# A token tower on one core: the prologue's x, second softmax and n turned on TensorE instead of by DMA

**Trace summary.** The page is one execution under the profiler, slowest core; times in us unless marked ns, Lnnn a source line. Parts: engine busy times, 40 slices in busy tenths (PEclk is TensorE's granted clock), DMA queues, the critical chain, the costliest instruction groups (busy, mean ns, idle before and its releaser), DMA issues.

```text
span 1768.3 us, 28691 instructions
## 1 busy us (share of the span) xinstructions
PE 1724.7 (98%) x7898; PEld 787.9 (45%) x7898; DVE 1237.2 (70%) x2940; ACT 913.2 (52%) x1771; POOL 981.3 (55%) x874
## 2 busy tenths in 40 slices
PE   7889999999999999999999999999999999999996
PEld 3334444444444444444444444444444444444442
DVE  4767667777776777767777777777777677776553
ACT  2345555455555545555554565555455454545532
POOL 3345556556565655656565555655555556555532
PEclk8889999999999999999999999999999999999998
DMA  6233544454344444444444444444534444544423
GB/s 193 66 71 78 114 105 112 105 119 100 84 117 105 111 106 113 93 99 116 104 110 113 93 102 107 112 104 110 121 78 109 107 110 104 117 102 90 90 65 91
DMA packets 537061, 183.17 MB, mean 104 GB/s; under 512 B 494656, under 2 KB 511552, under 8 KB 537024
## 3 DMA queue, kind: packets, MB, share of 16 engines
q1 hardware_dynamic: 532928, 174.34, 42.7%
q0 software_dynamic: 4096, 8.40, 2.1%
HBM read 23.21 MB, written 41.94 MB: 37 GB/s over the span
## 4 chain that ended last, share of the span: by engine, by line
PE 80%; DVE 7%; ACT 4%; issue 4%; DMA 2%; SPq 2%; POOL 0%; DVEq 0%; ACTq 0%; POOLq 0%
PE mm L515 21%; PE mm L516 21%; PE mm L517 21%; PE mm L582 5%; PE mm L583 5%; ACT w_sb L796 1%; DMA sel_t_lo<-sel_n_lo 1%; PE fr L525 1%; PE fr L526 1%; PE fr L527 1%; PE mm L598 1%; PE fr L539 1%; DVE stats L994 1%; DVE s_max L1044 1%; PE fr L540 1%
## 5 line engine op out<-in xcount | busy, mean ns | idle before, releaser
L438 POOL TENSOR_TENSOR n_lo<-w_sb,n_hi 128x512 f16<-128x512 f32 x128 | 148.4, 1159 | 247.1 <-ACT n_hi L803 246.8
L431 POOL TENSOR_TENSOR w_sb<-w_sb 128x512 f16<-128x512 f32 x128 | 152.0, 1187 | 192.1 <-ACT w_sb L825 192.0
L807 ACT ACTIVATE q_hi<-mm,q_bias 128x512 f16<-128x512 f32 x128 | 87.9, 687 | 248.6 <-PE mm L517 248.6
L582 PE MATMUL mm<-tern,n2t_hi 128*128 128x512 f16 x512 | 195.5, 382 | 10.9 <-DMA n2t_lo<-n_lo 10.9
L515 PE MATMUL mm<-nt_hi,m_hi 128*128 128x512 f16 x512 | 195.9, 383 | 6.5 <-DMA nt_lo<-n_lo 3.8
L515 PE MATMUL mm<-vo_hi,nt_hi 128*128 128x512 f16 x512 | 195.3, 381 | 6.5 <-DVE q_lo L1030 6.5
L516 PE MATMUL mm<-nt_lo,m_hi 128*128 128x512 f16 x512 | 195.9, 383 | 0.0
L517 PE MATMUL mm<-nt_hi,m_lo 128*128 128x512 f16 x512 | 195.8, 382 | 0.0
L583 PE MATMUL mm<-tern,n2t_lo 128*128 128x512 f16 x512 | 195.5, 382 | 0.0
L516 PE MATMUL mm<-vo_lo,nt_hi 128*128 128x512 f16 x512 | 195.2, 381 | 0.0
L517 PE MATMUL mm<-vo_hi,nt_lo 128*128 128x512 f16 x512 | 195.1, 381 | 0.0
(11 more groups left out here) (129 smaller groups left out, 3382.9 us busy)
## 6 DMA issues: line engine op xcount, KB each, us to landing
out_h<-res SPq DMA_DIRECT2D x64, 256.0 KB, 2.7
out_h<-w_sb SPq DMA_DIRECT2D x64, 256.0 KB, 2.6
x_turn<-x_blk SPq DMA_DIRECT2D x32, 256.0 KB, 2.2
x_t<-x_turn SPq DMA_DIRECT2D x128, 64.0 KB, 2.8
w_sb<-in_w_qkv SPq DMA_DIRECT2D x8, 256.0 KB, 4.6
gathered_sb<-in_emb,idx POOLq DMA_INDIRECT x128
nt_hi<-n_hi SPq DMA_TRANSPOSE x128, 2.3
nt_lo<-n_lo SPq DMA_TRANSPOSE x128, 2.3
```

Source lines behind the costliest of these rows:

```text
L431: nc.gpsimd.tensor_tensor(out=p_lo[:, j, :], in0=prob[:, j, :], in1=p_hi[:, j, :], op=ALU.subtract).then_inc(p_split, 1)
L438: nc.gpsimd.tensor_tensor(out=n2_lo[:, j, :], in0=n2[:, j, :], in1=n2_hi[:, j, :], op=ALU.subtract).then_inc(n2_split, 1)
L582: nc.tensor.matmul(dst[:, :], n2t_hi[:, c, half(j)], tern[:, c, :], start=(c == 0), stop=False)
L807: nc.scalar.activation(q_hi[:, j, :], mm[QUERY_BANK[j]][:, :], ACT.Identity, bias=q_bias[:, j:j + 1]).then_inc(q_high, 1)
```

**Timings so far.**

| what | value |
|---|---|
| time, median of three | 1768.45 us |
| profiled execution, its own time | 1770.05 us |
| its span | 1768.3 us |
| PE busy | 1724.7 us (98%), 7898 matmuls |
| DVE busy | 1237.2 us (70%) |
| ACT busy | 913.2 us (52%) |
| POOL busy | 981.3 us (55%) |
| granted TensorE clock, mean | 0.987 |
| longest single wait of PE | 10.9 us, the last batch's n2 transposes |

**Reference program.**

```python
x = emb_table[sequences] * sqrt(128) + positional_encoding      # [B, 512, 128]
x = transpose(x, (0, 2, 1))                                     # channels x tokens
xc = causal_conv(x, conv_w, 3 taps) + conv_b                    # [B, 128, 512]
def softpos(x, spos):                                           # spos [128, 128]
    sel = softmax(x, axis=1)                                    # over the 128 channels
    return concatenate([x, einsum('bjt,jk->bkt', sel, spos)], axis=1)
h = concatenate([softpos(x, spos0), softpos(xc, spos1)], axis=1)  # [B, 512, 512]

n = layernorm(h)
q, k, v = split(n @ w_qkv.T + b_qkv)
h = h + softmax(q @ k.T / sqrt(512)) @ v @ w_out.T + b_out
w_t = clip(round(weight / mean(abs(weight))), -1, 1) * mean(abs(weight))
h = h + layernorm(h) @ w_t.T + bias
```

**Change tried.** Of batch 0 alone, x, the second softmax and n are turned by TensorE into PSUM (`fr[1]` and four `mm` banks), and their hi and lo halves are taken from there by ScalarE and VectorE. The round trip through DRAM for x of batch 0, the DMA transposes of its second softmax and of n, and the matching GpSimd subtractions leave the lists; semaphore counts shift by one batch accordingly. The first softmax of batch 0 still goes by DMA. The merges are split and set around this chain, the wide bias copies and the small weights' lo halves go ahead of the first embedding on VectorE, and step(-1) is written out in an order of its own on PE and VectorE. There the first softmax of batch 2 and all of the ternary cut stand between the row terms and the value halves, and the convolution, extensions and softmaxes of batch 1 stand among the bias products. The comparison result `below` has `pt_hi` as its place. The loop of steps from step(0) on is unchanged.

```diff
+FIRST_NT_BANK = (4, 0, 1, 4)
...
-        below = prob
+        below = pt_hi
...
 # sync
-            spill_x(0)
-            move_x(0)
             sp.dma_start(w_out_sb[:, :, :], ...).then_inc(out_loaded, 16)
             turn_sel(0, 0)
             sp.dma_start(w_ffn_sb[:, :, :], ...).then_inc(ffn_loaded, 16)
-            turn_sel(0, 1)
             spill_x(1)
             move_x(1)
             turn_sel(1, 0)
-            for j in range(NT):
-                turn_n(0, 0, j)
...
 # tensor
             key_query_merge(1)
+            pe.wait_ge(xe_ready, 1)
+            for c in range(NT):
+                last = nc.tensor.transpose(fr[1][:, half(c)], xe[:, c, :], ident[:, :])
+            last.then_inc(first_x_turned, 1)
             key_query_merge(2)
             pe.wait_ge(small_split, 2)
             convolution(0)
-            key_query_merge(3)
+            key_query_merge(3, (0, 1))
+            pe.wait_ge(h_x_ready, 1)
+            conv_transpose(0, 0)
+            key_query_merge(3, (2, 3))
             extension(0, 0)
-            conv_transpose(0, 0)
             pe.wait_ge(out_loaded, 48)
             value_out_merge(0)
+            pe.wait_ge(softpos_step[1], SOFTPOS_STEPS)
+            for c in range(NT):
+                last = nc.tensor.transpose(fr[1][:, half(c)], chan[1][:, c, :], ident[:, :])
+            last.then_inc(first_sel_turned, 1)
+            value_out_merge(1)
+            extension(0, 1)
+            value_out_merge(2)
+            value_out_merge(3)
+            convolution(1)
             pe.wait_ge(wide_ready, 8)
...
+            pe.wait_ge(merged_split, NT + 3)
+            for j in range(NT):
+                pe.wait_ge(n_ready, j + 1)
+                if j == 3:
+                    pe.wait_ge(first_nt_split, 1)
+                for c in range(NT):
+                    last = nc.tensor.transpose(mm[FIRST_NT_BANK[j]][:, half(c)], n[:, j, half(c)], ident[:, :])
+                last.then_inc(first_nt_turned, 1)
+            extension(1, 0)
+            conv_transpose(1, 1)
...
+            pe.wait_ge(merged_split, 2 * NT)
+            queries(0, 0, 0)
+            queries(0, 0, 1)
+            queries(0, 0, 2)
             pe.wait_ge(abs_ready, 1)
             pe.wait_ge(bias_ready, 3)
-            nc.tensor.matmul(mm[4][:, 0:1], ones[:, :], wsum[:, :], start=True, stop=True).then_inc(abs_total, 1)
+            nc.tensor.matmul(mm[2][:, 0:1], ones[:, :], wsum[:, :], start=True, stop=True).then_inc(abs_total, 1)
+            extension(1, 1)
+            queries(0, 0, 3)
+            pe.wait_ge(q_split, 4)
+            values(0, 0, 0)
+            pe.wait_ge(tern_step, 1)
+            for j in range(1, NT):
+                values(0, 0, j)
...
 # scalar, last part of the prologue
+            merged_half(vo_hi, 3, NT)
             for j in range(NT):
-                n_half(0, j)
-            merged_half(vo_hi, 3, NT)
+                act.wait_ge(first_nt_turned, j + 1)
+                nc.scalar.activation(nt_hi[0][:, :, half(j)],
+                                     mm[FIRST_NT_BANK[j]][:, :].rearrange("p (c k) -> p c k", c=NT), ACT.Copy
+                                     ).then_inc(first_nt_high, 1)
...
 # vector, last part of the prologue
+            ln1_scale(0)
+            channel_softmax(1, 0)
+            dve.wait_ge(ffn_loaded, 32)
+            nc.vector.tensor_reduce(wsum[:, :], ...).then_inc(abs_ready, 1)
+            x_rest(1)
+            merged_rest(vo_lo, vo_hi, 2, NT)
+            merged_rest(vo_lo, vo_hi, 3, NT)
...
+            for j in range(NT):
+                dve.wait_ge(first_nt_high, j + 1)
+                nc.vector.tensor_tensor(out=nt_lo[0][:, :, half(j)],
+                                        in0=mm[FIRST_NT_BANK[j]][:, :].rearrange("p (c k) -> p c k", c=NT),
+                                        in1=nt_hi[0][:, :, half(j)], op=ALU.subtract).then_inc(first_nt_split, 1)
+            embed(2)
+            dve.wait_ge(h_conv_ready, 2)
+            ln1_stats(1, X_BLK)
+            ln1_stats(1, CONV_BLK)
+            channel_shift(2, 0)
+            turn_x(2)
+            channel_shift(1, 1)
+            dve.wait_ge(h_ext_ready, 3)
+            ln1_stats(1, XEXT_BLK)
             dve.wait_ge(bias_mm_ready, 2)
+            nc.vector.tensor_copy(key_row[:, :], mm[2][:, :]).then_inc(bias_ready, 1)
+            channel_softmax(1, 1)
+            channel_softmax(2, 0)
...
+            dve.wait_ge(bias_ready, 4)
+            for j in range(NT):
+                query_row_term(0, j)
+            for j in range(NT - 1):
+                query_rest(0, j)
...
+            dve.wait_ge(h_ext_ready, 4)
+            ln1_stats(1, CEXT_BLK)
+            ln1_finish_stats(1)
+            query_rest(0, NT - 1)
+            ln1_scale(1)
+            x_rest(2)
...
 # tensor and vector
-            step(-1, 1, S=False, G=False)
             step(0, 0, G=False)
```

More of the change, by code:

```diff
@@ L176, in lm_tower @@
         rows_gathered = sem("rows_gathered")
+        first_x_turned = sem("first_x_turned")
+        first_sel_turned = sem("first_sel_turned")
+        first_sel_high, first_sel_split = sem("first_sel_high"), sem("first_sel_split")
+        first_nt_turned = sem("first_nt_turned")
+        first_nt_high, first_nt_split = sem("first_nt_high"), sem("first_nt_split")
         xe_ready = sem("xe_ready")
@@ L248, in spill_x @@
             def spill_x(e):
-                sp.wait_ge(x_turned, e + 1)
+                sp.wait_ge(x_turned, e)
                 settle()
@@ L253, in move_x @@
             def move_x(e):
-                sp.wait_ge(x_spilled, 16 * e + 16)
+                sp.wait_ge(x_spilled, 16 * e)
                 settle()
-                if not early(e, 1):
+                if not early(e, 2):
                     sp.wait_ge(h_x_ready, e)
@@ L266, in turn_sel @@
             def turn_sel(i, w):
-                sp.wait_ge(sel_high[w], i + 1)
+                sp.wait_ge(sel_high[w], i + (1 - w))
                 settle()
@@ L272, in turn_sel @@
                 sp.dma_start_transpose(sel_t_hi[w][:, :, :], sel_n_hi[w][:, :]).then_inc(sel_landed[w], 16)
-                sp.wait_ge(sel_split[w], i + 1)
+                sp.wait_ge(sel_split[w], i + (1 - w))
                 settle()
@@ L280, in turn_n @@
                     settle()
-                sp.wait_ge(n_high, 4 * g + (j + 1))
+                sp.wait_ge(n_high, 4 * g + (j - 3))
                 settle()
                 sp.dma_start_transpose(nt_hi[p][:, :, half(j)], n_hi[:, j, :]).then_inc(nt_landed, 16)
-                sp.wait_ge(n_split, 4 * g + (j + 1))
+                sp.wait_ge(n_split, 4 * g + (j - 3))
                 settle()
@@ L413, in sel_rest @@
             def sel_rest(i, w):
-                pool.wait_ge(sel_high[w], i + 1)
-                if not early(i, 1):
-                    pool.wait_ge(sel_landed[w], 32 * i)
+                pool.wait_ge(sel_high[w], i + (1 - w))
+                if not early(i, 1 + w):
+                    pool.wait_ge(sel_landed[w], 32 * (i - w))
                 nc.gpsimd.tensor_tensor(out=sel_n_lo[w][:, :], in0=chan[w][:, :, :].rearrange("p c k -> p (c k)"),
@@ L420, in n_rest @@
             def n_rest(g, j):
-                pool.wait_ge(n_high, 4 * g + (j + 1))
-                if j == 0 and not early(g, 1):
-                    pool.wait_ge(nt_landed, 128 * g)
+                pool.wait_ge(n_high, 4 * g + (j - 3))
+                if j == 0 and not early(g, 2):
+                    pool.wait_ge(nt_landed, 128 * g - 128)
                 nc.gpsimd.tensor_tensor(out=n_lo[:, j, :], in0=n[:, j, :], in1=n_hi[:, j, :],
@@ L462, in _ @@
             gather(2)
-            sel_rest(0, 1)
             sel_rest(1, 0)
-            for j in range(NT):
-                n_rest(0, j)
             def step(b, p, S=True, G=True, QV=True, TW=True, FR=True, more=True):
@@ L531, in extension @@
             def extension(g, w):
-                pe.wait_ge(sel_landed[w], 32 * g + 32)
+                if w == 1 and early(g, 1):
+                    pe.wait_ge(first_sel_split, 1)
+                else:
+                    pe.wait_ge(sel_landed[w], 32 * (g + 1 - w))
                 if w == 0:
@@ L551, in queries @@
             def queries(f, p, j):
-                if j == 0:
-                    pe.wait_ge(nt_landed, 128 * f + 128)
+                if j == 0 and early(f, 1):
+                    pe.wait_ge(first_nt_split, 4)
+                elif j == 0:
+                    pe.wait_ge(nt_landed, 128 * f)
                 split_product(mm[QUERY_BANK[j]], lambda c: m_hi[:, c, half(j)], lambda c: m_lo[:, c, half(j)],
@@ L585, in ffn, with key_query_merge @@
                 last.then_inc(f_ready, 1)
-            def key_query_merge(c):
+            def key_query_merge(c, tiles=range(NT)):
                 pe.wait_ge(qk_loaded[c], 32)
-                for j in range(NT):
+                for j in tiles:
```

(143 more changed lines are left out.)

**After the run.** Change in run time: -0.5%.

The changed kernel took 1758.63 us, the median of four runs (1757.76 to 1759.02), against 1768.32 us for the kernel before (four runs, 1764.58 to 1768.49). The ratio is 0.995, 95% interval 0.9932 to 0.9967: faster by 9.7 us, where 18 us were forecast. The direction was forecast, the size is about half of it, and the time lies at the upper edge of the range that was stated.

The account below looks back on a forecast made before the run. The steady loop was taken as bound by TensorE, busy 98% of the span, so gains lay before the second batch's convolution. 8 + 6 + 4 + 6 - 3 - 3 = 18 us gave 1750.5 us, range 1743 to 1759.

Parts of the forecast that it names:

- 8 for x of batch 0: Before the second key-query merge: TensorE transposes replace x's DRAM round trip, removing 6.3 us wait and about 2 us half clock.
- 6 for n: Sixteen n transposes and halves, some 4 us, replace an 11.5 us DMA chain; about 6 us with wait and half clock.
- 4 for a VectorE stall ahead of the last query half: The q_lo wait, mostly one 5.24 us VectorE instruction; may recur elsewhere, so 6 to 9 us times one half, about 4.
- 6 for better order: More order between biases, merges and n before the second batch's convolution may save 6 us more.
- 3 for the added transposes: On TensorE, 24 added transposes cost about 3 us.
- 3 for a wait on batch 1's x: Convolution of batch 1 waits on an x that VectorE releases after normalising, costing about 3 us.
- both kernels issue the same work: From the second batch's convolution at 105.64 us TensorE's work is the same, so an earlier start carries to the end unchanged.
- The strongest way to be slower: VectorE's in-order queue keeps q_lo back: three new waits of 8 us, each with half clock, give 1776 us; slower 0.03.

**Why the prediction was too large: two orders gave back what the turning of n had won.**

**What was forecast.** 1750.5 us, 18 us of gain: 8 for x of batch 0, 6 for n, 4 for a VectorE stall ahead of the last query half, 6 for better order, less 3 for the added transposes and 3 for a wait on batch 1's x. Measured were 1758.63 us, ratio 0.995 (0.9932 to 0.9967), 9.7 us of gain.

**The main cause.** The whole change is worth no more, within the uncertainty, than its first part alone. With only the x of batch 0 turned on TensorE the kernel took 1760.24 us (ratio 0.9945), with everything 1758.63 us (0.995). The rest could have been worth another 14 us: with two groups of instructions set elsewhere the changed kernel took 1746.01 us. Of that, the new order gave 12.6 us back, in two separate places. The two sizes below are differences of medians and uncertain by some 3 us each.

**First place: the convolution of batch 1, charged with 3 us, cost some 8 us.** This is the term of the sum that was mis-sized most. In the changed order TensorE reaches that convolution at 40.2 us and waits 4.2 us for x_lo. ScalarE's list releases it only after the four normalisations of batch 0, which ran from 39.63 to 42.5 us. With the convolution behind the transposes of n the kernel took 1750.03 us, 8.6 us less. The stretch from the last merge to the first query shortened by 9.1 us. Of that, 4.2 us were waits and about 2.3 us were the convolution and what came right behind it, which ran at 1.2 GHz from the wait until 49.0 us. So the wait with its own half clock is 6.5 us. The prediction charged a half clock behind the waits it removed, and its 3 us did not even cover the wait it foresaw.

The remaining 2.6 us or so came from a second stretch at 1.2 GHz, 52.5 to 62.5 us. It did not stand behind a wait: the clock had been whole from 49.5 to 52 us, and fell while forty matmuls of one column ran (the bias products). With the convolution later it lasted only some 3 us. That part may be chance: with the ternary cut moved alone, and TensorE's order here as in the changed kernel, it lasted 6.8 us. A wait of 1.4 us stood inside it in both. In the kernel before, the clock fell during the same forty matmuls too, from about 40.2 to 47.0 us.

The clock at 1.2 GHz in the wait and behind it, 42.5 to 49.0 us, agrees with the Trainium skill, "TensorE: Matmul & The Clock Gate", section "What's actually happening", which says that the default state is throttled and that activity releases it. The same page's section "Wait — 56ns, not 53.3ns?" gives 426.7 ns and 215.7 ns between the starts of 512-column matmuls at either level; the convolution here shows 0.43 and 0.22 us.

**Second place: the ternary cut, not in the sum at all, cost 4.6 us.** In the kernel before, VectorE cut the weights ahead of step(-1). The change put the two instructions (2.18 and 2.33 us) between the value halves, behind an x_lo for which VectorE had just been idle 6.1 us. VectorE then began step(0) 6.4 us behind TensorE, not 1.4, the scores' exponentials came late, and TensorE's wait for the last of them went from 2.7 to 6.1 us with a clock of 0.83 from 100 to 120 us. With the cut in the idle gap the wait was 2.7 us again, step(0) took 48.3 us in place of 54.3, and the kernel took 1754.06 us, 4.6 us less. The prediction's sentence that both kernels issue the same work from the second batch's convolution on is true of TensorE's list. Its conclusion, that an earlier start is carried to the end unchanged, is what failed. It looked at the start of one engine: TensorE entered step(0) 13.85 us earlier, VectorE only 8.85 us (98.23 against 107.08 us), and step(0) took 4.66 us longer.

**x of batch 0, forecast 8 us: right within what can be told apart.** Done alone it gave 8.1 us against the first median of the kernel before and 9.1 us against the median of the runs made with it. TensorE's timeline shows 6.8 us of that at the start of the loop; the rest appears only towards the end of the run and is not explained. The four transposes began at 14.72 us, and the convolution followed the merge behind them with no wait, at 18.65 us in place of 24.74.

**n, stall and order, 6 + 4 + 6 less 3 for transposes, so 13 us: right as a sum only.** The difference between x alone (1760.24 us) and the whole with both orders mended (1746.01 us) is 14.2 us. How it divides among the turning of n, that of the second softmax and the order was not tried one by one, so the agreement does not show that the single terms were right. The transposes were put too low: the 24 took about 4.2 us of TensorE (0.44, 0.44 and 3.34 us, in the run with the convolution later) where 3 us were counted, and the sixteen of n with their halves took about 5 us where 4 us were. In the traces the wait of 3.8 us for n's DMA transposes is gone. The wait for q_lo fell from 6.5 to 1.6 us, because the last query half now stands ahead of the layer norm scale in VectorE's list. The long instruction of that scale is still there, behind it: 5.22 us before, 2.19 us after.

**The strongest way to be slower** was a VectorE queue that holds the last query half back in three new waits of 8 us. It did not come: the wait for q_lo was 1.6 us, and with the convolution moved the values started 9.6 us earlier (71.80 in place of 81.42 us), with the same wait. VectorE's queue did delay TensorE one stage later, in step(0), for the scores.

**What to carry to other kernels.**

When a prologue is shortened, compare where each engine enters the loop, not only the bound one: here TensorE was 13.9 us earlier and VectorE 8.9 us, and the difference came back as a wait. Work without a deadline, such as a weight cut that is wanted a step later, belongs in an idle gap of its engine and not behind one. Price a wait of TensorE with the work at half clock behind it, also where the change itself brings the wait: here one of 4.2 us cost at least 6.5 us. Look at the clock behind a run of very small matmuls too, even where TensorE never waits.

**What the runs showed of the hardware.**

- During the forty matmuls of one column, or right behind them, the granted clock fell to 1.2 GHz in all six traces. In five of them TensorE did not wait between the last stretch at full clock and the fall; with the convolution later alone a wait of 0.44 us coincides with it. In the kernel before the clock was 1.00 from 37 to 40 us and 0.50 from 40.5 to 46.5 us with TensorE busy throughout, and the 512-column merge behind them took 5.73 us, not 3.60. No run took these matmuls out, so that they are the cause is argued from their place alone.
- fp32 transposes of 128x128 followed each other every 0.11 us at a clock of 1.00 (four in 0.44 us, at 14.67 us of the changed kernel) and every 0.21 us at 1.2 GHz (sixteen in 3.34 us, with the convolution later).
- One VectorE instruction on 128x4 elements, the first of the layer norm scale for batch 1, took 5.22 us in the kernel before, 5.08 us with x alone turned and 2.19 to 3.00 us in the changed kernel and its variants. The three behind it take 0.16 us each, and its inputs were ready. The first instruction of that scale is long for other batches too, though less: for batch 2 it took 0.53 to 1.73 us in five traces and 3.13 us with the ternary cut early. What holds it was not tried.
- The kernel before spread over 7 us in seven runs on one chip (1764.88 to 1771.83), the changed one over 1.3 us in four. The cause was not looked for. It is one reason why a gain of a few us is told here with the marks in the traces beside it.
